# Four integrator steps in place of two in the body of VectorE's loop

## The diff under test

VectorE's loop takes four steps in one body, 127 times, where it took two in one body, 255 times. What follows the loop, once, holds the rest of four steps in place of two. The order of the computing instructions is the same, and so are the loops of TensorE and ScalarE.

```diff
 UNROLLED = 2
+UNROLLED_SUMS = 4
...
-            between = [(u + 1) % STAGES for u in range(STAGES * UNROLLED - 1)]
+            between = [(u + 1) % STAGES for u in range(STAGES * UNROLLED_SUMS - 1)]
             until_rest(0, 1)
-            with dve.Fori(2, 2 + STAGES * (STEPS - UNROLLED), STAGES * UNROLLED) as now:
+            with dve.Fori(2, 2 + STAGES * (STEPS - UNROLLED_SUMS), STAGES * UNROLLED_SUMS) as now:
                 after_rest(0, now, now)
                 for s in between:
                     now = stage(s, now)
                 until_rest(0, now)
-            now = 2 + STAGES * (STEPS - UNROLLED)
+            now = 2 + STAGES * (STEPS - UNROLLED_SUMS)
             after_rest(0, now, now)
             for s in between:
                 now = stage(s, now)
             trace(STEPS * COLS)
```

## What the kernel has to compute

```python
def _derivative(q, p, drive, coupling, bias):
    i_couple = jnp.tanh(q) @ coupling.T
    dq = q - q ** 3 / 3.0 - p + drive + i_couple + bias
    dp = EPSILON * (q + ALPHA - BETA * p)
    return (dq, dp)
...
def scan_fn(carry, drive):
    q, p = carry
    q, p = _rk4_step(q, p, drive, coupling, bias)   # four derivatives, then a clip
    return ((q, p), q)
...
x = x + _L0_cond_ref(x, cond_2048, ...)             # attention
x = x + _L1_cond_ref(cond_2048, cond_2048, x, ...)  # 512 steps, q of every step is the output
```

## Baseline

| what | value |
|---|---|
| time, median of 3 runs | 5347.1 us (5346.37 to 5348.34) |
| profiled execution | 5347.43 us, its span 5345.6 us |
| VectorE busy | 5083.5 us (95%), 34637 instructions |
| TensorE busy, matmuls | 4526.9 us (85%) |
| ScalarE busy | 2400.2 us (45%) |
| chain that ended last | VectorE 73%, TensorE 17%, issue 9% |
| L882 (`cubic_of`), 2049 times | 459.1 us busy, 79.2 us idle ahead of it, most of it issue (68.2 us) |
| TensorE's granted clock | 9 tenths or more in every slice |

### One profiled run, no edit

The page is one execution under the profiler, slowest core; times in us unless marked ns, Lnnn a source line. Parts: engine busy times, 40 slices in busy tenths (PEclk is TensorE's granted clock), DMA queues, the critical chain, the costliest instruction groups (busy, mean ns, idle before and its releaser), DMA issues.

```text
span 5345.6 us, 848383 instructions
## 1 busy us (share of the span) xinstructions
PE 4526.9 (85%) x394763; PEld 3996.6 (75%) x394763; DVE 5083.5 (95%) x34637; ACT 2400.2 (45%) x11015; POOL 5.7 (0%) x16
## 2 busy tenths in 40 slices
PE   7988888888888888888888888888888888888888
PEld 3447777777777777777777777777777777777777
DVE  6769999999999999999999999999999999999999
ACT  4434444444444444444444444444444444444444
POOL 0000000000000000000000000000000000000000
PEclk9999999999999999999999999999999999999999
DMA  5100000000000000000000000000000000000000
GB/s 234 50 18 0 0 8 0 8 0 8 0 0 8 0 8 0 8 0 0 8 0 8 0 8 0 0 8 0 8 0 8 0 0 8 0 8 0 8 0 8
DMA packets 11602, 57.14 MB, mean 11 GB/s; under 512 B 2616, under 2 KB 2616, under 8 KB 8512
## 3 DMA queue, kind: packets, MB, share of 16 engines
q1 hardware_dynamic: 11056, 55.84, 2.6%
q10 hardware_dynamic: 528, 1.05, 0.1%
HBM read 40.11 MB, written 16.78 MB: 11 GB/s over the span
## 4 chain that ended last, share of the span: by engine, by line
DVE 73%; PE 17%; issue 9%; DVEq 0%; DMA 0%; ACT 0%; SPq 0%; ACTq 0%
DVE xb L701 30%; DVE xb L862 19%; PE ps L652 12%; DVE tanh_parts L701 9%; DVE xb L882 5%; DVE xb L988 3%; DVE xb L977 2%; DVE drive L701 2%; PE ps L540 2%; DVE xb L984 1%; DVE xb L899 1%; PE ps L558 1%; PE ps L594 1%; PE ps L583 1%; PE ps L572 1%
## 5 line engine op out<-in xcount | busy, mean ns | idle before, releaser
L652 PE MATMUL ps<-coup,tanh_parts 128*8 128x96 f16 (+1 forms) x393408 | 4198.1, 202 | 774.3 <-DVE tanh_parts L701 757.2
L652 PEld LDWEIGHTS ps<-coup,tanh_parts 128*8 128x8 f16 x393408 | 3836.7, 87 | 1136.4 <-DVE tanh_parts L701 745.0
L701 DVE SCALAR_TENSOR_TENSOR xb<-xb 128x64 f32<-128x64 f32 (+2 forms) x16899 | 2848.1, 197 | 17.7
L461 ACT ACTIVATE xb<-xb 128x24 f32<-128x24 f32 (+1 forms) x6147 | 1354.2, 220 | 2522.9 <-DVE xb L701 2504.4
L862 DVE STREAM_TRANSPOSE xb<-ps 128x96 f32<-128x96 f32 (+1 forms) x6144 | 1600.0, 267 | 33.2 <-PE ps L652 14.2
L701 DVE SCALAR_TENSOR_TENSOR tanh_parts<-xb,first_now 128x24 f16<-128x24 f32 (+1 forms) x6147 | 1066.2, 173 | 0.0
L504 ACT ACTIVATE xb<-xb 128x64 f32<-128x64 f32 x2048 | 499.0, 244 | 102.4 <-DVE xb L988 102.4
L882 DVE SCALAR_TENSOR_TENSOR xb<-xb 128x64 f32<-128x64 f32 x2049 | 459.1, 224 | 79.2 <-issue 68.2
L988 DVE TENSOR_SCALAR xb<-xb 128x64 f32<-128x64 f32 x512 | 161.1, 315 | 7.1
L977 DVE TENSOR_SCALAR xb<-xb 128x64 f32<-128x64 f32 x512 | 158.3, 309 | 0.0
L479 ACT ACTIVATE first_now<-xb 128x64 f16<-128x64 f32 x512 | 131.3, 256 | 52.8
(11 more groups left out here) (69 smaller groups left out, 695.2 us busy)
## 6 DMA issues: line engine op xcount, KB each, us to landing
xb<-in_x SPq DMA_DIRECT2D x8, 2048.0 KB, 7.9
drive<-in_x_pt SPq DMA_DIRECT2D x8, 2048.0 KB, 24.5
out_pt<-drive SPq DMA_DIRECT2D x16, 1024.0 KB, 5.5
drive<-in_coupling_t SPq DMA_DIRECT2D x8, 512.0 KB, 11.4
mask_v<-in_cond SPq DMA_DIRECT2D x8, 132.0 KB
probs<-in_wo ACTq DMA_DIRECT2D x1, 1024.0 KB, 5.7
w_qkv<-in_wq SPq DMA_DIRECT2D x1, 64.0 KB, 4.1
w_qkv<-in_wk SPq DMA_DIRECT2D x1, 64.0 KB, 5.3
```

The costliest lines, as they stand in the source:

```text
L461: nc.scalar.activation(cols(tanh_sb, CHUNKS[j]), cols(q, CHUNKS[j]), ACT.Tanh, scale=unit_of[1.0])\
L652: last = nc.tensor.matmul(product(s, j)[SQ * g:SQ * g + B * (parts.stop - parts.start), :], tanh_parts[:, weights, k, B * parts.start:B * ...
L701: return V.scalar_tensor_tensor(out=out, in0=a, scalar=factor, in1=c, op0=ALU.mult, op1=op1)
```

## On the chip

Faster: a run takes 0.58% less time than it did.

| kernel | time | ratio to before |
|---|---|---|
| before | 5346.77 us (4 runs, 5346.37 to 5348.34) | |
| after | 5315.97 us (4 runs, 5315.28 to 5316.34) | 0.9942 [0.9929, 0.9954] |

A forecast was written before the change was run, and what follows sets the result against it. VectorE, busy 95% of the span, was taken to bound the kernel; removing 128 of 255 branches back at 0.23 us each saves 29 us, giving 5318 us, range 5306 to 5349 us.

The forecast's parts named there:

- waits behind it: VectorE after the branch back: these waits take up the rest of the 0.31 us idle, so 0.23 us reach the end.
- The way to slower: VectorE's longer loop body no longer held on the chip: 127 fetches, 2 us each, 254 us, giving 5572 us; one in five.
- the 310 to 320 that were estimated: Instructions in VectorE's four-step body, said to fit a window of two 256-instruction blocks unless it starts late in a block.
- the sum of the forecast for a fetch at every branch: VectorE's loop: 127 bodies at an estimated 2 us per fetch, 254 us, less the 29 us gain: 5572 us.

## Looking back

### Why the prediction was right

**What it rested on.** The forecast was 5318 us, and the measured time is 5315.97 us. It read in the profile before that VectorE is busy 95% of the span and idle for 0.31 us at one line, once per loop body, for nothing but issue. It took that for the branch back of the loop. This was right, and it is the main cause of the outcome: 128 fewer branches back at 0.24 us each. With the body cut to one step (256 branches more) the kernel took 5406.5 us, 0.233 us per branch, and the idle time ahead of the body's first instruction went from 79.2 to 155.2 us; with four steps it went to 37.5 us. In the trace the instruction behind a branch back starts 0.31 to 0.32 us after it, and VectorE starts nothing in between. No other line of VectorE gained as much.

**The size.** The forecast multiplied 128 by 0.23 us, the difference between a step with the branch and one without it, and not by the 0.31 us of idle time. Measured: 0.241 us. In the trace after, the first instruction of the body comes 0.34 us sooner without the branch, and 0.10 us of that is lost three instructions later, ahead of the transpose of the next product. The forecast called this "waits behind it"; what the 0.10 us wait for wasn't isolated.

**Which part of the branch.** The forecast didn't say. A register addition and a compare-and-branch that goes on to the next instruction, put in the middle of the four-step body, cost nothing (5314.7 us): the next instruction started 0.09 us after that branch. The two-step body placed at the start of a block of code took 5338.9 us: 0.05 us less at each branch back, against 3.1 us once for a jump into the loop that the placing adds. So the price is that of going back, the register move behind the branch included, and a small part of it depends on where the body lies.

**The way to slower.** The forecast gave one chance in five to a body that is no longer held on the chip and priced the fetch at 2 us. With four steps this didn't happen: the two queues of instructions moved 0.27 MB in the whole execution. In the trace VectorE executes 306 instructions from one branch back to the next, just below the 310 to 320 that were estimated. That no body was fetched anew in the kernel before was right too, but the forecast read it from the queue q8, which doesn't show it: q8 moved 0.20 MB in every run. The queue that carries the code of this loop is q14, with 0.05 MB before, 0.07 MB with four steps and 3.66 MB with eight. The mechanism is real, though, and its price was set too low: with eight steps and 606 executed instructions per body the kernel took 5536.1 us, with 2.9 us of idle time at each of 62 branches. Each cost some 4 us, since TensorE's clock fell behind nearly every wait. By the sum of the forecast for a fetch at every branch, four steps at 4.1 us in place of 0.23 us would have been about 5810 us (5318 + 127 x 3.87), as an estimate, and not 5572 us. The Trainium skill (Runtime: NRT & Kernel Launch, Instruction fetch mechanics) has it that a taken branch to code outside the window of two blocks, 512 instructions, must wait for a fetch; both bodies here agree, 306 executed instructions without a fetch and 606 with one.

### What to carry to other kernels

When an engine that is busy nearly all of the span is idle for "issue" once per loop body, at the body's first instruction, count the bodies and price the branch by two neighbouring steps, one with it and one without, rather than by the idle time alone. Here that gave 0.23 us and the chip 0.24 us. Lengthen the body only as far as its code stays held: count its instructions, and watch every queue of instructions in the page, because one doubling more turned a gain of 31 us into a loss of 189 us against the two-step body.

### What was unexpected

- The wait for code was paid twice. Behind 61 of 62 waits of about 3 us TensorE's clock fell to its lower level; in the wait looked at closely the granted clock was 0.59 over the 3 us that followed, TensorE took over the path, and a branch with 2.9 us of idle time cost about 4 us. Over the whole span the granted clock was 0.975, against 0.995 before.
- A compare-and-branch that goes on to the next instruction, with the addition ahead of it, is free on an engine that is 96% busy: 255 more instructions, and no time. Taken back into a body that is held, a branch has its next instruction 0.27 to 0.32 us behind it; not taken, 0.09 to 0.10 us (medians).
- Moving the loop's first instruction to the start of a block of code made the two-step kernel 8.0 us faster (ratio 0.9986 [0.9976, 0.9995]), although the one jump that this adds ahead of the loop had its next instruction as late as 3.1 us behind it.
